# An attention-and-scatter kernel: other sub-batches, one transfer for both weights, first last memories in float32

**Trace summary.** One profiled execution on the slowest core, in us unless ns is written; L12 is line 12 of the kernel. 1 busy time (PEld: TensorE's weight loads), 2 busy tenths in 40 slices (PEclk: granted clock), 3 DMA queues, 4 the chain that ended last, 5 costly groups with the idle time before them and its releaser, 6 DMA issues.

```text
span 52.6 us, 1760 instructions; the slowest of 8 cores (49.4 to 52.6 us)
## 1 busy us (share of the span) xinstructions
PE 37.3 (71%) x1031; PEld 23.5 (45%) x519; DVE 27.5 (52%) x50; ACT 24.6 (47%) x46; POOL 2.8 (5%) x13
## 2 busy tenths in 40 slices
PE   2973096999985999995899999933649997920000
PEld 2832041861202525634845756923449895900000
DVE  0099999930000003999998993295799910030000
ACT  0542013540815536776688864792423588560000
POOL 4826000000000000000000000000000000000000
PEclk9999999999999999999999999998555555555555
DMA  0494999999930000000007276246607098997420
GB/s 0 95 268 98 267 310 327 296 273 287 336 145 16 0 0 0 0 0 0 0 12 295 83 308 232 93 190 257 251 33 283 2 366 345 392 369 307 156 78 7
DMA packets 3399, 8.91 MB, mean 169 GB/s; under 512 B 384, under 2 KB 1024, under 8 KB 3392
## 3 DMA queue, kind: packets, MB, share of 16 engines
q1 hardware_dynamic: 3168, 8.59, 46.7%
q10 hardware_dynamic: 224, 0.21, 2.5%
HBM read 3.56 MB, written 5.24 MB: 167 GB/s over the span
## 4 chain that ended last, share of the span: by engine, by line
PE 55%; DVE 13%; DMA 10%; issue 5%; ACT 4%; ACTq 2%
PE pair_ps L472 15%; PE pair_ps L529 13%; DMA rest<-rest_dram 10%; PE pair_ps L552 8%; PE s_ps L502 7%; DVE major_hot L346 6%; PE pair_ps L486 4%; PE pair_ps L449 3%; PE pair_ps L458 3%; ACT l_parts L248 2%; PE misc_ps L516 2%; DVE weighted L395 2%; ACT out_sb L288 2%; DVE minor_hot L346 1%; ACTq L237 1%
## 5 line engine op out<-in xcount | busy, mean ns | idle before, releaser
L552 PE MATMUL pair_ps<-weighted,major_hot 50*128 50x40 bf16 x256 | 12.6, 189 | 1.9 <-issue 1.2
L552 PEld LDWEIGHTS pair_ps<-weighted,major_hot 50*128 50x128 bf16 x256 | 11.7, 101 | 3.7 <-issue 3.5
L529 PE MATMUL pair_ps<-weighted,major_hot 50*128 50x40 bf16 x512 | 12.8, 189 | 0.5 <-issue 0.4
L288 ACT ACTIVATE out_sb<-pair_ps 128x880 f32<-128x880 f32 (+3 forms) x12 | 10.3, 865 | 5.1 <-PE pair_ps L529 5.0
L472 PE MATMUL pair_ps<-x,rest 64*64 64x384 f32 (+4 forms) x72 | 10.2, 638 | 2.0 <-DMA rest<-rest_dram 2.0
L346 DVE TENSOR_TENSOR major_hot<-iota,major 128x2048 bf16<-128x2048 bf16 x8 | 9.5, 1213 | 0.0
L395 DVE TENSOR_TENSOR weighted<-minor_hot,parts 128x1320 bf16<-128x1320 bf16 (+3 forms) x12 | 9.2, 816 | 0.1
L257 ACT ACTIVATE h<-pair_ps 128x768 f32<-128x768 f32 (+4 forms) x9 | 6.8, 763 | 4.9 <-PE pair_ps L486 4.9
L362 DVE TENSOR_REDUCE neg_max<-misc_ps 32x2 f32<-32x100 f32 (+1 forms) x3 | 0.7, 248 | 11.4 <-PE misc_ps L516 11.4
L502 PE MATMUL s_ps<-h,rest 128*32 128x160 f32 (+1 forms) x60 | 4.7, 405 | 0.0
L486 PEld LDWEIGHTS pair_ps<-eye,l_parts 48*128 48x128 bf16 x52 | 1.5, 101 | 6.6 <-issue 5.3
(11 more groups left out here) (38 smaller groups left out, 23.4 us busy)
## 6 DMA issues: line engine op xcount, KB each, us to landing
x<-x_dram SPq DMA_DIRECT2D x5, 384.0 KB, 10.5
out<-out_sb SPq DMA_DIRECT2D x4, 480.0 KB, 3.8
out<-out_sb SPq DMA_DIRECT2D x4, 440.0 KB, 2.8
out<-out_sb SPq DMA_DIRECT2D x3, 400.0 KB, 3.4
x<-x_dram SPq DMA_DIRECT2D x1, 448.0 KB, 10.3
x<-x_dram SPq DMA_DIRECT2D x1, 416.0 KB, 7.7
out<-out_sb SPq DMA_DIRECT2D x1, 240.0 KB, 5.2
x<-x_dram SPq DMA_DIRECT2D x1, 224.0 KB, 4.8
```

The costliest lines, as they stand in the source:

```text
L288: act.activation(to[:, 0:rows, :], pair_ps[OUT_PAIR[i]][:, 0:rows, 0:n], ACT.Copy)\
L529: return pe.add_instruction(mybir.InstMatmult(name=nc.get_next_instruction_name(), engine=mybir.EngineType.PE, ins=[pe.lower_ap(moving), p ...
L552: pe.matmul(to, hots, weighted[tokens, g, 0, :], start=True, stop=False)
```

**Timings so far.**

| | before |
|---|---|
| time, median of 3 runs | 55.28 us (53.91 to 55.83) |
| time of the profiled execution | 54.44 us |
| its span, slowest core (cores: 49.4 to 52.6) | 52.6 us |
| TensorE matmuls busy | 37.3 us, 71% of the span |
| VectorE busy | 27.5 us, 52% |
| ScalarE busy | 24.6 us, 47% |
| read from HBM / written | 3.56 MB / 5.24 MB |
| mean granted TensorE clock, that core | 0.847 |

**Task.**

```python
# all_memory (2048, 50, 64), last_memory (2048, 64), seq_item (2048, 50) in 0..4999; float32
a = jnp.einsum('bsh,kh->bsk', all_memory, Ur)
l = jnp.einsum('bh,kh->bk', last_memory, Wr)
h = jnp.tanh(a + l[:, None, :])
scores = jnp.einsum('bsh,h->bs', h, Vr_w) + Vr_b
probs = jax.nn.softmax(scores, axis=-1)
out = jnp.zeros((B, 5000)).at[jnp.arange(B)[:, None], seq_item].add(probs)
```

**Modification.** The sub-batches become 32, 64 and 32 pairs, in eleven groups of at most 320 columns. The first transfer of ScalarE's queue holds both weights and the last memories on 128 partitions; the first sub-batch's last-memory term is computed straight into the accumulators by float32 matmuls (`first_l`) ahead of the projections, and the other two sub-batches keep the bf16 parts. The scores are issued in three parts per sub-batch, the first and second before the last projections. The softmax has one row, not one pair, per partition. VectorE makes the first bf16 part too (ScalarE did), builds the eighth and last chunk of one-hot classes before the third weighing instead of before the seventh, and evicts the whole last unit but one; before, it evicted half of the last. There are 13 units; the output units rotate over bank pairs 2, then 0, 1, 2. The warm-up matmuls are six in bf16 over 512 columns instead of five in float32 over 128.

```diff
-SUB = (32, 32, 64)
...
-GROUP_S = ((7, 6, 12), (13, 12), (7, 6, 6, 6))
+GROUP_S = ((10, 10, 5), (5, 5, 5, 5, 5), (10, 10, 5))
...
-SIZES = (11, 11, 10, 11, 11, 10, 12, 12, 12, 12, 10, 6)
+SIZES = (11, 11, 10, 11, 11, 11, 11, 10, 10, 11, 11, 6, 4)
...
+BY_DVE = (UNITS - 2,)
...
 BANK_PAIRS = 3
-OUT_PAIR = (2, 2, 2, 1, 2, 0, 1, 2, 0, 1, 2, 0)
+GROUP_PAIR = tuple(n if n < BANK_PAIRS else n % 2 for n in range(len(GROUPS)))
+OUT_PAIR = (2, 2, 2, 0, 1, 2, 0, 1, 2, 0, 1, 2, 0)
...
-WARM = 5
+WARM = 6
...
-        lead = sb("lead", [HID, LEAD_COLS])
-        w_t = lead[:, 0:HID]
-        last_first = lead[:, FIRST_AT:LATE_AT].rearrange("h (r b m) -> h r b m", r=2, m=HALF)
...
+        lead = sb("lead", [P, LEAD_COLS])
+        u_t, w_t = lead[:, 0:HID], lead[:, W_AT:W_AT + HID]
+        last_first = lead[:, FIRST_AT:LATE_AT]
+        last_late = lead[:, LATE_AT:].rearrange("p (b g) -> p b g", g=BLOCK)
+        last4 = sb("last4", [P, LATE_BLOCKS, HALF])
...
-        sc = sb("sc", [MOST, SUBS, 2, SEQ])
-        prob = sb("prob", [MOST, SUBS, 2, HALF])
...
+        sc = sb("sc", [P, SUBS, SEQ])
+        prob = sb("prob", [P, SUBS, HALF])
...
         s_ps = ctx.enter_context(nc.psum_tensor("s_ps", [P, 512], F32))
         misc_ps = ctx.enter_context(nc.psum_tensor("misc_ps", [P, 512], F32))
-        l_ps, warm_ps = pair_ps[2][:, 0, :], pair_ps[2][:, 1, :]
-        t_ps = misc_ps[0:MOST, 0:SCORE_S * STRIPS * PICKED].rearrange("g (j q) -> g j q", j=SCORE_S)
+        l_ps, warm_ps = misc_ps[:, 0:LATE_COLS], pair_ps[2][:, 1, :]
...
             def exponentials(u):
                 act.wait_ge(max_ready, u + 1)
-                g = SUB[u]
-                for r in range(2):
-                    at = VALID + 2
-                    ins = act.activation(sc[0:g, u, r, :].rearrange("g (j m) -> g j m", j=SCORE_S),
-                                         t_ps[0:g, :, at * r:at * r + VALID], ACT.Exp,
-                                         bias=neg_max[0:g, u, r:r + 1], accum_out=e_sum[0:g, u, r:r + 1])
-                ins.then_inc(e_ready, 1)
-
-            def first_part(u):
-                act.wait_ge(pt_full, u + 1)
-                act.activation(parts2[:, SUB_AT[u]:SUB_AT[u + 1], 0, :],
-                               p_ps[:, 0:SUB[u]].unsqueeze(2).to_broadcast((P, SUB[u], 2)),
-                               ACT.Copy).then_inc(first_part_ready, 1)
+                rows = slice(0, 2 * SUB[u])
+                act.activation(sc[rows, u, :].rearrange("g (j m) -> g j m", j=SCORE_S), t_ps[rows, :, 0:VALID],
+                               ACT.Exp, bias=neg_max[rows, u:u + 1], accum_out=e_sum[rows, u:u + 1])\
+                    .then_inc(e_ready, 1)
 
...
+            def evacuate(i):
+                dve.wait_ge(out_full, i + 1)
+                dve.tensor_copy(out_sb[:, unit_cols(i)].rearrange("p (r m) -> p r m", r=2),
+                                pair_ps[OUT_PAIR[i]][:, :, 0:MINORS * SIZES[i]]).then_inc(out_by_dve, 1)
+
...
             majors(0)
             majors(1)
-            minors(0)
             majors(2)
             majors(3)
+            minors(0)
+            majors(4)
+            majors(5)
+            maxima(0)
             minors(1)
-            maxima(0)
-            majors(4)
             normalise(0)
-            majors(5)
-            other_parts(0)
+            majors(6)
+            split(0)
             weigh(0)
+            weigh(1)
+            minors(2)
+            majors(7)
             maxima(1)
-            weigh(1)
             weigh(2)
             normalise(1)
-            majors(6)
-            other_parts(1)
+            minors(3)
+            split(1)
             weigh(3)
             weigh(4)
             weigh(5)
-            minors(2)
+            weigh(6)
+            weigh(7)
             maxima(2)
-            majors(7)
-            minors(3)
+            weigh(8)
             normalise(2)
-            other_parts(2)
-            for i in range(6, UNITS):
+            split(2)
+            for i in range(9, UNITS):
                 weigh(i)
-            dve.wait_ge(out_full, UNITS)
-            i, n = UNITS - 1, MINORS * SIZES[-1]
-            dve.tensor_copy(out_sb[:, unit_cols(i)].rearrange("p (r m) -> p r m", r=2)[:, 1, :],
-                            pair_ps[OUT_PAIR[i]][:, 1, 0:n]).then_inc(out_by_dve, 1)
+            for i in BY_DVE:
+                evacuate(i)
 
...
+            def first_l(n):
+                cols, steps = GROUP_COLS[n], GROUPS[n][2]
+                if n == 0:
                     pe.wait_ge(lead_loaded, 16)
-                from_blocks = last4 if late else last_first
-                for n, b in enumerate(range(BLOCKS)[l_blocks(late)]):
+                for half in range(2):
                     for r in range(2):
-                        ins = pe.matmul(l_ps[HALF * r:HALF * (r + 1), HID * b:HID * (b + 1)], from_blocks[:, r, n, :], w_t,
+                        row = slice(HALF * r, HALF * (r + 1))
+                        to = pair_ps[GROUP_PAIR[n]][HALF * half:HALF * (half + 1), r, 0:cols]
+                        pe.matmul(to.rearrange("k (s g) -> k s g", g=SUB[0]), w_t[row, :],
+                                  last_first[row, :].unsqueeze(1).to_broadcast((HID, steps, SUB[0])),
+                                  start=True, stop=False, skip_group_check=True)
+
...
+            def late_l():
+                pe.wait_ge(pool_step, LAST4_AT)
+                for b in range(LATE_BLOCKS):
+                    for r in range(2):
+                        row = slice(HALF * r, HALF * (r + 1))
+                        ins = pe.matmul(l_ps[row, HID * b:HID * (b + 1)], last4[row, b, :], w_t[row, :],
                                         start=b == 0, stop=False, skip_group_check=True)
                 ins.then_inc(l_full, 1)
 
...
             def project(n):
-                cols = GROUP_COLS[n]
-                if n == 0:
-                    pe.wait_ge(rest_loaded, 16)
+                cols, first = GROUP_COLS[n], n < FIRST_GROUPS
+                before = [m for m in range(n) if GROUP_PAIR[m] == GROUP_PAIR[n]]
                 pe.wait_ge(x_loaded[n], 16)
-                if n >= 2:
-                    pe.wait_ge(h_ready, n - 1)
+                if before:
+                    pe.wait_ge(h_ready, before[-1] + 1)
                 for half in range(2):
                     at = X_AT[n] + cols * half
                     for r in range(2):
                         row = slice(HALF * r, HALF * (r + 1))
-                        pe.matmul(pair_ps[n % 2][HALF * half:HALF * (half + 1), r, 0:cols], u_t[row, :],
-                                  x[row, at:at + cols], start=True, stop=False, skip_group_check=True)
+                        ins = pe.matmul(pair_ps[GROUP_PAIR[n]][HALF * half:HALF * (half + 1), r, 0:cols], u_t[row, :],
+                                        x[row, at:at + cols], start=not first, stop=first, skip_group_check=True)
+                if first:
+                    ins.then_inc(a_full, 1)
 
...
-            def score(u):
-                pe.wait_ge(h_ready, GROUPS_TO[u])
-                if u:
+            def score(u, t):
+                steps = min(STEPS, 2 * SCORE_S * (t + 1))
+                if u == 0 and t == 0:
+                    pe.wait_ge(rest_loaded, 16)
+                pe.wait_ge(h_ready, group_of(u, steps - 1) + 1)
+                if u and t == 0:
                     pe.wait_ge(s_copied, u)
                 n = SCORE_S * SUB[u]
-                for t in range(LAYERS):
-                    for r in range(2):
-                        for b in range(2):
-                            i, c = 2 * t + b, 2 * r + b
-                            if SCORE_S * i < STEPS:
-                                ins = pe.matmul(s_ps[32 * c:32 * (c + 1), 0:n], rest[:, V_AT + 32 * t:V_AT + 32 * (t + 1)],
-                                                h[u][:, r, n * i:n * (i + 1)], start=t == 0, stop=t == LAYERS - 1 - b,
-                                                skip_group_check=True)
-                ins.then_inc(s_full, 1)
+                for r in range(2):
+                    for b in range(2):
+                        i, c = 2 * t + b, 2 * r + b
+                        if SCORE_S * i < STEPS:
+                            ins = pe.matmul(s_ps[32 * c:32 * (c + 1), 0:n], rest[:, 32 * t:32 * (t + 1)],
+                                            h[u][:, r, n * i:n * (i + 1)], start=t == 0, stop=t == LAYERS - 1 - b,
+                                            skip_group_check=True)
+                if t == LAYERS - 1:
+                    ins.then_inc(s_full, 1)
 
...
-                    ins = pe.matmul(t_ps[0:g, j, :].rearrange("g (c m) -> g c m", c=STRIPS),
-                                    s_sb[:, u, g * j:g * (j + 1)], pick, start=True, stop=True)
+                    for r in range(2):
+                        row = slice(HALF * r, HALF * (r + 1))
```

(160 more changed lines are left out.)

93 lines of the change are left out of this document (36 added, 57 removed).

**Estimate beforehand.** TensorE's order was taken as the bound, then the store drain: from 24.5 us, 10.9 + 5.5 + 1 us ends near 42 us; with the drain 1 us shorter, span about 48 us, time 50.4 us, range 48.4 to 53.2 us.

**Effect.** The edit saved 15.7% of the run time.

The kernel after the change takes 45.87 us (45.84 to 45.93) where the kernel before took 54.99 us (53.91 to 55.83): a ratio of 0.843 (95% interval 0.827 to 0.859), 9.1 us less. The profiled execution took 45.84 us, with a span of 43.8 us on its slowest core; all eight spans lie between 42.8 and 43.8 us, where those of before lay between 49.4 and 52.6 us.

What follows compares the result with a forecast made beforehand.

Steps and rivals of the forecast that it cites:

- What bounds the kernel: Whole kernel: TensorE's order sets the time from about 6 us to 45.7 us, then the stores drain for 6 us.
- The start of the scatter: First scatter on TensorE: about 24.5 us, hardly before the old 25.1 us, because more projections are queued ahead of it.
- What the pulled-forward scores are worth: Before the first scatter: the first scores come about 3 us earlier, as float32 last-memory matmuls replace two rounds of parts.
- The one transfer: At the first projection: it no longer waits 2.0 us for the second transfer.
- The last softmax: Behind the last scores: 32 pairs, not 64, depend on it; the 1.6 us wait for probabilities shrinks below 1 us.
- The full clock for the scatter: TensorE from 24.5 us: 128 pairs at 0.085 = 10.9 us, other work 5.5 us, waits 1 us, ending near 42 us.
- The drain: Stores after TensorE's work: 1 us less, as only 4 to 6 pairs are in the last units.
- The strongest way to be wrong: Middle softmax: TensorE stalls, clock halves near 28 us, 90 pairs at 0.104 us and dearer float32 work end near 55.5 us.

**Why the prediction was wrong in size and right in direction.**

The main cause of the 9.1 us is that TensorE no longer pauses ahead of the first scatter and so works at its full rate there: the first scatter starts 6.4 us earlier, 4.2 us of that idle time that is gone and 2.2 us fewer busy, although more matmuls run there. With the float32 last-memory term put back to the bf16 parts, and the early order that these need, the changed kernel took 50.5 us, 4.6 us more; the cores that kept the full rate there all the same had the spans of the changed kernel. And with only useless matmuls added, the six of the new warm-up and more in the early waits, the kernel before took 52.3 us, 2.7 us less, three of its cores with spans of 46.6 to 47.2 us, where the range had been 49.4 to 52.6 us; the new warm-up alone gained it nothing (55.0 us beside 54.8 us). The second cause is the order of the sub-batches: with 32, 32 and 64 pairs put back the changed kernel took 48.4 us, 2.5 us more. 4.6 and 2.5 make 7.1 of the 9.1 us. The rest, about 2 us, was not separated: the scores in three parts, the softmax rows, VectorE's order and the units at the end were not tried alone, and the parts need not add up.

The forecast was faster, 50.4 us within 48.4 to 53.2 us; the time is 45.87 us, and a gain of 9.1 us is about twice the one foreseen.

- **What bounds the kernel: right.** TensorE's program sets the time, and the stores drain behind it. After the change it is busy for all of the 15.0 us from 3.7 us to the first scatter.
- **The start of the scatter: this is the step that failed.** It was put at about 24.5 us, "hardly before the old 25.1 us", since more projections stand ahead of it, and from there "the gain lies behind that". It started at 18.7 us, and 6.4 of the 8.8 us by which the longest span shrank lie ahead of it. No price was given for those projections; the 24.5 us leaned on the old start, and the early work of the kernel before ran at half rate: 1.49 us for most of a 384-column projection, where the same shape takes 0.88 us at 23 us. At full rate a 320-column projection takes 0.77 us, and the work ahead of the scatter takes 15.0 us in place of 21.4 us, pauses included. The rows of one shape at two times, 1.82 and 1.02 us for the same 20 score matmuls, were in the trace before and would have told it; the stated granted clock of 1.00 hid it.
- **What the pulled-forward scores are worth: mis-sized.** The first scores were put 3 us earlier. They end at 11.3 us in place of 18.7 us, 7.4 us earlier.
- **The one transfer: wrong as a gain.** It was counted as a wait of 2.0 us removed. The changed kernel with U back in the second transfer took 45.55 us, no more than with one transfer: the float32 matmuls already fill that time on six of the eight cores.
- **The last softmax: right in its mechanism, and only half counted.** The forecast had one wait behind it, 1.6 us for the probabilities, and wanted it below 1 us. There were two: TensorE also waited 1.23 us for the first weighing that needs those probabilities, a wait for which the profile names no releaser. Before they were 2.9 us together; after, the first is gone and the second is 0.85 us. With the old order of sub-batches put back they are 2.5 us, and the kernel takes 2.5 us more.
- **The full clock for the scatter: wrong, and it hid part of the first error.** The scatter phase was put at 10.9 + 5.5 + 1 = 17.4 us at full clock. It took 20.0 us: TensorE waited 3.0 us in three places, the first of 1.4 us at 28.6 us, and behind it the granted clock fell to 0.50, 1.2 GHz, and stayed there. So the end of TensorE's work, put near 42 us, came at 38.7 us: 5.8 us too late from the start and 2.6 us too short from the scatter.
- **The drain: about right.** 1 us less was expected. TensorE's end had been read as 45.7 us, where the last eviction starts; its last matmuls ran until 46.3 us, so the drain fell from 6.3 to 5.1 us, by 1.2 us.
- **The strongest way to be wrong, a stall at the middle softmax with the clock halved near 28 us:** the clock did halve at about 30 us, behind the 1.4 us without work at 28.6 us and not at the softmax. It cost far less than forecast, an estimated 1.1 us: some 60 pairs were left, at 0.104 us a pair (182 matmuls, 30 pairs, in 3.16 us) in place of 0.085, and no projection.

The Trainium skill, on the page "TensorE: Matmul & The Clock Gate", in the part "The HAM clock gate (the "warmup" mystery)", says that the lower rate of TensorE is the default and that activity releases the full one. The runs agree: 1.34 us turns into 0.77 us for the same eight matmuls once the engine has worked without a break from 1 us on, and added matmuls that nothing reads made the kernel before 2.7 us faster. The same part warns that the recorded clock events on this chip were seen to be unreliable. The trace agrees: the kernel before has a stated 1.00 from 9.8 to 19.8 us, while the same kernel with another warm-up has 0.50 there, with the same 1.82 us for the scores.

**What to carry to other kernels.**

Before any row is used as a price, find the same shape at another time of the same trace: if it takes half as long later, the early rows are at half rate whatever clock is stated, and the first question is what broke TensorE's stream of work. A change that swaps a chain of short waits for more matmuls can pay more than the waits that it removes: with the bf16 parts back, waits of 1.9 us on the slowest core went with 4.8 us more of span. Where one engine's rate differs from core to core, look at every core, since the slowest sets the time. Put the small sub-batch last: what counts is how much work that does not need the last values is left to cover their whole chain, here the softmax, the parts and the first weighing. And where a wait has no named releaser, look at what the program waits for there and when that ended: 0.1 us before TensorE went on, it was the cause.

**What the runs showed of the hardware that was not expected.**

- Pauses well under 1 us among the early matmuls went with a fall of the rate on some cores and not on others of one execution: with the last memories in bf16 parts, core 3 kept the full rate behind waits of 0.77 and 0.75 us and had a span of 43.7 us, and core 0 fell behind 0.34, 0.77 and 0.75 us and had 48.6 us. Why one falls and the other does not is open.
- Those cores with the full rate started the scatter 1.8 us later than the kernel after (20.5 against 18.7 us) and had the same span. Core 3 of both runs shows what took it up: it started 1.6 us later, waited 2.2 in place of 3.2 us among the scatters, and drained for 0.5 us less.
- With the new order of work, TensorE issues nothing for 0.8 to 2.2 us once inside the seventh unit, where the program waits for nothing: 1.1 to 2.2 us on the eight cores of the kernel after, near 28.6 us, on cores 0, 4, 6 and 7 behind the fifth weight load of that unit. The kernel before has at most 0.9 us inside a unit (1.2 us with the new warm-up), and the old sub-batches 0.7 us. What holds TensorE is open.
- Once the granted clock has fallen there, it stays at 0.50 to the end of the program, although TensorE works without a pause from 35.5 us to 38.7 us in the kernel after.
